# Tokenizer output product turned round: weights held, tokens moving, in two halves; images in pieces

### What is the reference?

```python
def _L0_tok_ref(x, W1, b1, W2, b2, W3, b3):        # x: (4, 64, 56, 56)
    t = _unfold3x3(x)                              # (4, 3136, 576)
    h1 = relu(einsum('bld,dc->blc', t, W1) + b1)   # 64 channels
    s = sigmoid(einsum('blc,cd->bld', h1, W2) + b2)
    return einsum('bld,dc->blc', t * s, W3) + b3   # the "out" product: 576 -> 64

def step(S, inp):                                  # RWKV, one token
    r_t, dec_t, k_t, v_t, kk_t, a_t = inp
    b_t = kk_t * a_t
    sa = einsum('bvk,bk->bv', S, -kk_t)
    S = S * dec_t[:, None, :] + sa[:, :, None] * b_t[:, None, :] + v_t[:, :, None] * k_t[:, None, :]
    o_t = einsum('bvk,bk->bv', S, r_t)
    return (S, o_t)

h = tokenizer(x, ...)
h = h + rwkv(layernorm(h), ...)
h = h + moe(layernorm(h), ...)
h = h + attention(layernorm(h))
h = h + moe1(layernorm(h), ...)
```

### What does the change do?

In the tokenizer the weights become the stationary operand of the out product and the 448 tokens move (`parts`); even chunks are summed in partitions 0 to 63 of a bank, odd ones in 64 to 127. ScalarE copies the bank to SBUF, and one step later four matmuls with two identity matrices below each other (`twice`) add the halves and turn them to rows. The gate logits get a ring of four banks in place of five, since `pa` takes one. The images are loaded in four pieces each, one in each of the first four steps of the image before (the first image's at the start). `finish` and the statistics come a step later, the normed rows have four buffers in place of two, and the turns after the last tile use the banks of the gate logits. In the recurrence, the keyed product goes ahead of the hidden layer with its state part first, and the output's three products are grouped by kind for both halves.

```diff
             def keyed(i, p):
-                pe.wait_ge(s_maskk, 2 * i + 2)
-                pe.wait_ge(s_V, i + 1)
                 wait(pe, s_O, i)
-                for t in range(2):
-                    pe.matmul(pN[:, t, :], PM[:, p, t, 256:384], V[:, p, t, :], start=True, stop=False)
                 pe.wait_ge(s_Z, i + 1)
                 for t in range(2):
                     h = slice(t * D, t * D + D)
-                    m = pe.matmul(pN[:, t, :], FT[h, p, Q * 128:Q * 128 + 128], flat(Z[h, p]), start=False, stop=True)
+                    pe.matmul(pN[:, t, :], FT[h, p, Q * 128:Q * 128 + 128], flat(Z[h, p]), start=True, stop=False)
+                pe.wait_ge(s_maskk, 2 * i + 2)
+                pe.wait_ge(s_V, i + 1)
+                for t in range(2):
+                    m = pe.matmul(pN[:, t, :], PM[:, p, t, 256:384], V[:, p, t, :], start=False, stop=True)
                 m.then_inc(s_pN, 1)
...
-            def out(i, p, t):
-                if t == 0:
-                    pe.wait_ge(s_Z, i + 2)
-                h = slice(t * D, t * D + D)
-                pe.matmul(pO[:, t, :], PM[:, p, t, 384:512], V[:, p, t, :], start=True, stop=False)
-                pe.matmul(pO[:, t, :], PM[:, p, t, 128:256], U[:, t, :], start=False, stop=False)
-                m = pe.matmul(pO[:, t, :], FT[h, p, R * 128:R * 128 + 128], flat(Z[h, p]), start=False, stop=True)
-                if t == 1:
-                    m.then_inc(s_pO, 1)
+            def out_values(i, p):
+                pe.wait_ge(s_Z, i + 2)
+                for t in range(2):
+                    pe.matmul(pO[:, t, :], PM[:, p, t, 384:512], V[:, p, t, :], start=True, stop=False)
+
+            def out(i, p):
+                for t in range(2):
+                    pe.matmul(pO[:, t, :], PM[:, p, t, 128:256], U[:, t, :], start=False, stop=False)
+                for t in range(2):
+                    h = slice(t * D, t * D + D)
+                    m = pe.matmul(pO[:, t, :], FT[h, p, R * 128:R * 128 + 128], flat(Z[h, p]), start=False, stop=True)
+                m.then_inc(s_pO, 1)
...
                 if inv: products(i, p)
+                if state: keyed(*s)
                 if front: hidden(*f)
-                if state: keyed(*s)
...
-                if state: out(*s, 0)
+                if state: out_values(*s)
                 if inv: inner(i, p, 4)
-                if state: out(*s, 1)
+                if state: out(*s)
...
+        RING = 4
-        FIRST_ROWS = ROWS + 1
+        BOUNDS = [0, ROWS + 1, 3 * ROWS + 1, 5 * ROWS + 1, IMG]
+        PIECES = len(BOUNDS) - 1
...
-        STAT_AT = {(t, m): (2 * t + 1) * NT + m + 2 for t in range(2) for m in range(NT)}
+        STAT_AT = {(t, m): (2 * t + 1) * NT + m + 3 for t in range(2) for m in range(NT)}
...
+        bank = lambda t, m: pT if APPLY_AT[t, m] < NTI else pS[group(t, m) % 4]
...
-                    if n % NT == NT - 1 and n // NT + 2 < BATCH:
-                        load_image(n // NT + 2, 0, IMG, s_x[n // NT % 2])
...
+                if n % NT < PIECES and 1 + n // NT < BATCH:
+                    load_piece(1 + n // NT, n % NT)
...
+            def parts(n):
...
+                pe.wait_ge(s_u, NCH * n + NCH)
+                for q in range(NCH):
+                    K = 128 if q < NCH - 1 else CH
+                    p = q % 2 * CH
+                    m = pe.matmul(pa[p:p + CH, 0:TILE], w3[0:K, q, :], u[0:K, n % 2, q, :], start=(q < 2), stop=(q >= NCH - 2))
+                m.then_inc(s_pa, 1)
+
             def out(n):
-                if n == 0:
-                    pe.wait_ge(s_w3, 32)
+                pe.wait_ge(s_oT, n + 1)
                 if n >= 1:
                     pe.wait_ge(s_ev, n)
-                pe.wait_ge(s_u, NCH * n + NCH)
                 for g in range(4):
-                    for q in range(NCH):
-                        K = 128 if q < NCH - 1 else CH
-                        m = pe.matmul(po[0:SUB, g * CH:(g + 1) * CH], u[0:K, n % 2, q, g * SUB:(g + 1) * SUB],
-                                      w3[0:K, q, :], start=(q == 0), stop=(q == NCH - 1))
+                    m = pe.matmul(po[0:SUB, g * CH:(g + 1) * CH], oT[:, g * SUB:(g + 1) * SUB], twice[:, :], start=True, stop=True)
                 m.then_inc(s_out, 1)
...
-                if n < NTI: out(n)
+                if 1 <= n <= NTI: out(n - 1)
+                if n < NTI: parts(n)
...
+            def parts(n):
+                act.wait_ge(s_pa, n + 1)
...
+                act.activation(oT[:, :], pa[:, 0:TILE], ACT.Copy).then_inc(s_oT, 1)
```

More of the change, by code:

```diff
@@ L890, in tokenizer @@
         u = sb("u", [128, 2, NCH, TILE])
+        oT = sb("oT", [128, TILE])
+        twice = sb("twice", [128, CH])
         hst = sb("hst", [SUB, 2, 4, CH])
@@ L894, in tokenizer @@
         sq = sb("sq", [128, GRP, D])
-        xn = sb("xn", [128, 2, GRP, D])
+        XN = 4
+        xn = sb("xn", [128, XN, GRP, D])
         st = sb("st", [128, 4, NT * GRP])
         pc = ps("pc", [128, 512])
-        pS = [ps(f"pS{q}", [128, 512]) for q in range(NCH)]
+        pS = [ps(f"pS{q}", [128, 512]) for q in range(RING)]
+        pa = ps("pa", [128, 512])
         po = ps("po", [128, 512])
@@ L903, in tokenizer @@
         s_split = sem("weights_split")
-        s_first = sem("first_rows_in")
-        s_x = [sem(f"image_in{k}") for k in range(2)]
+        s_x = [[sem(f"image{k}_piece{j}_in") for j in range(PIECES)] for k in range(2)]
         s_st = [sem(f"stored{k}") for k in range(2)]
         s_in = [sem(f"tokens_in{k}") for k in range(2)]
-        s_conv, s_relu, s_low, s_gate, s_sig, s_u, s_out, s_ev = (sem(x) for x in (
-            "conv", "relu", "low_part", "gate_logits", "gates", "gated", "out", "out_copied"))
+        s_conv, s_relu, s_low, s_gate, s_sig, s_u, s_pa, s_oT, s_out, s_ev = (sem(x) for x in (
+            "conv", "relu", "low_part", "gate_logits", "gates", "gated", "parts", "parts_copied", "out", "out_copied"))
         s_mix, s_gs, s_norm, s_sq, s_root, s_xn, s_nT, s_feat, s_shift = (sem(x) for x in (
@@ L916, in tokenizer @@
         STATS = 6
+        LAG = 3
         WEIGHTS_AT = 6
-        STAT_AT = {(t, m): (2 * t + 1) * NT + m + 2 for t in range(2) for m in range(NT)}
+        STAT_AT = {(t, m): (2 * t + 1) * NT + m + 3 for t in range(2) for m in range(NT)}
         ROOTS = [(0, 0, 7), (1, 0, 4), (1, 4, 7)]
@@ L921, in tokenizer @@
         APPLY_AT = {(0, m): ROOT_AT[0] + 1 + m for m in range(NT)}
-        APPLY_AT.update({(1, m): ROOT_AT[1] + 1 + m // 2 for m in range(4)})
+        APPLY_AT.update({(1, m): ROOT_AT[1] + 1 for m in range(4)})
         APPLY_AT.update({(1, m): ROOT_AT[2] + 1 for m in range(4, NT)})
@@ L926, in tokenizer @@
         group = lambda t, m: t * NT + m
+        bank = lambda t, m: pT if APPLY_AT[t, m] < NTI else pS[group(t, m) % 4]
+        last_in = lambda t, m: max([0] + [group(*y) + 1 for y in APPLY_AT if group(*y) < group(t, m) and bank(*y) is bank(t, m)])
         statistics_at = lambda n: [x for x in STAT_AT if STAT_AT[x] == n]
@@ L957, in _, with load_piece @@
         def _(sp):
-            def load_image(b, lo, hi, s):
+            def load_piece(b, j):
+                lo, hi = BOUNDS[j:j + 2]
                 for buf, shift in ((xa, 0), (xa, 1), (xb, 0), (xb, PAD)):
@@ L962, in load_image @@
                     v = buf[p0:p0 + CH, b % 2, o:o + (hi - lo) * PAD].rearrange("p (r c) -> p r c", c=PAD)
-                    sp.dma_start(v[:, :, 0:IMG], x[b][:, lo:hi, :]).then_inc(s, 16)
-            load_image(0, 0, FIRST_ROWS, s_first)
+                    sp.dma_start(v[:, :, 0:IMG], x[b][:, lo:hi, :]).then_inc(s_x[b % 2][j], 16)
+            load_piece(0, 0)
             sp.dma_start(w1[:, :, :], W1p.rearrange("(q p) c -> p q c", p=128)).then_inc(s_w1, 16)
@@ L971, in _ @@
             sp.dma_start(b2s[:, :], b2p.rearrange("(q p) -> p q", p=128), allow_slow_non_contiguous=True).then_inc(s_w2, 16)
-            load_image(0, FIRST_ROWS, IMG, s_x[0])
+            load_piece(0, 1)
             sp.dma_start(w3[:, :, :], W3p.rearrange("(q p) c -> p q c", p=128)).then_inc(s_w3, 16)
             sp.dma_start(b3s[:, :], b3.rearrange("(a c) -> a c", a=1).broadcast_to([SUB, CH])).then_inc(s_w3, 16)
-            load_image(1, 0, IMG, s_x[1])
-            weights_load(sp, w, c, ins, cst, s_win, s_bwz)
+            for p in (0, CH):
+                sp.dma_start(twice[p:p + CH, :], cst["eye"][0:CH, 0:CH]).then_inc(s_w3, 16)
+            for j in range(2, PIECES):
+                load_piece(0, j)
             for n in range(STEPS):
@@ L980, in _ @@
                     sp.dma_start(hA_v[:, n], hst[:, n % 2]).then_inc(s_st[n % 2], 16)
-                    if n % NT == NT - 1 and n // NT + 2 < BATCH:
-                        load_image(n // NT + 2, 0, IMG, s_x[n // NT % 2])
-                for t, m in statistics_at(n + 1):
+                for t, m in statistics_at(n + 2):
                     g, last = group(t, m), (2 * t + 1) * NT + m
@@ L991, in _ @@
```

(86 more changed lines are left out.)

### Where does the old version spend its time?

How to read it: one execution, slowest core, us unless ns; L and a number is a source line. 1 busy time by engine, 2 the same in 40 slices (tenths; PEclk the granted TensorE clock), 3 DMA queues, 4 the chain that set the end, 5 groups by cost and what they waited for, 6 DMA issues and landing times. The chain is left out here.

```text
span 4155.2 us, 74251 instructions
## 1 busy us (share of the span) xinstructions
PE 3808.8 (92%) x22772; PEld 2515.0 (61%) x22772; DVE 3092.4 (74%) x5548; ACT 2780.0 (67%) x5879; POOL 381.7 (9%) x506
## 2 busy tenths in 40 slices
PE   7987899999995899899999999999999999999465
PEld 5766788888875677555555555555555555556365
DVE  3445665666657677788998998999899899898544
ACT  3344454555542666688888888888888888885132
POOL 0000111111111000000000000000000000001757
PEclk8977999999995899999999999999999999997587
DMA  7600000000003000110100000000000000000232
GB/s 91 88 12 19 1 0 0 0 0 0 0 0 79 19 9 1 58 40 0 5 5 0 9 5 0 5 5 5 0 5 5 0 5 5 0 0 22 68 82 64
DMA packets 207746, 73.85 MB, mean 18 GB/s; under 512 B 190705, under 2 KB 200177, under 8 KB 207633
## 3 DMA queue, kind: packets, MB, share of 16 engines
q1 hardware_dynamic: 200400, 61.43, 7.9%
q0 software_dynamic: 7232, 10.95, 0.8%
HBM read 36.65 MB, written 29.33 MB: 16 GB/s over the span
## 5 line engine op out<-in xcount | busy, mean ns | idle before, releaser
L2079 DVE TENSOR_TENSOR D_El<-D_E,D_Eh 128x896 f16<-128x896 f32 x1372 | 1498.2, 1092 | 217.4 <-ACT D_E L2064 193.9
L2064 ACT ACTIVATE D_E<-D_pS 128x896 f32<-128x896 f32 x1372 | 1240.1, 915 | 0.0
L2063 ACT ACTIVATE D_Eh<-D_pS 128x896 f16<-128x896 f32 x686 | 629.0, 917 | 215.6 <-PE D_pO L2041 210.3
L2023 PE MATMUL D_pS<-D_qhi,Fhl 128*128 128x448 f16 x2744 | 744.6, 353 | 6.1 <-DMA D_qlo<-Fhl 6.1
L2041 PE MATMUL D_pO<-D_Eh,ftok 128*128 128x448 f16 x2744 | 743.4, 353 | 1.5 <-DVE D_El L2079 1.5
L2023 PE MATMUL D_pS<-D_qlo,Fhl 128*128 128x448 f16 x2744 | 743.9, 353 | 0.0
L2041 PE MATMUL D_pO<-D_El,ftok 128*128 128x448 f16 x2744 | 743.1, 352 | 0.0
L2077 DVE CAST D_Eh<-D_E 128x896 f16<-128x896 f32 x686 | 425.1, 620 | 0.0
L2023 PEld LDWEIGHTS D_pS<-D_qhi,Fhl 128*128 (+1 forms) x2744 | 268.6, 98 | 257.7 <-DMA D_qlo<-Fhl 6.4
L2041 PEld LDWEIGHTS D_pO<-D_Eh,ftok 128*128 (+1 forms) x2744 | 266.1, 98 | 259.3 <-DVE D_El L2079 9.4
L2023 PEld LDWEIGHTS D_pS<-D_qlo,Fhl 128*128 (+1 forms) x2744 | 268.6, 98 | 251.2 <-issue 1.1
(11 more groups left out here) (339 smaller groups left out, 4998.9 us busy)
## 6 DMA issues: line engine op xcount, KB each, us to landing
expert_rows<-D_zeros SPq DMA_DIRECT2D x32, 265.4 KB
A_xa<-in_x SPq DMA_DIRECT2D x6, 784.0 KB, 11.5
A_xb<-in_x SPq DMA_DIRECT2D x6, 784.0 KB, 15.1
E_rest<-expert_rows SPq DMA_DIRECT2D x24, 146.0 KB
h_tokens<-A_hst SPq DMA_DIRECT2D x28, 112.0 KB, 2.0
A_hin<-h_tokens SPq DMA_DIRECT2D x28, 112.0 KB, 2.8
O_hin<-h_tokens SPq DMA_DIRECT2D x28, 112.0 KB, 2.6
h_rwkv<-O_ho SPq DMA_DIRECT2D x28, 112.0 KB, 2.5
```

What stands on the lines that cost most here:

```text
L2023: m = pe.matmul(pS[:, r % 3, half, 0:QH], keys, q[:, b % 2, half * QH:half * QH + QH], start=(q is qhi), stop=(q is qlo))
L2063: act.activation(Eh[:, r % 3], pS[:, r % 3, :, 0:QH], ACT.Exp, scale=1.0 / (FS * FS))
L2064: act.activation(E[:, r % 3], pS[:, r % 3, :, 0:QH], ACT.Exp, scale=1.0 / (FS * FS), accum_out=den[:, bass.ds(b * U + n, 1)]).then_inc(s_E, 1)
L2079: dve.tensor_tensor(El[:, r % 3], E[:, r % 3], Eh[:, r % 3], ALU.subtract).then_inc(s_lo, 1)
```

### How long did it take before?

| | us | share of the span |
|---|---|---|
| median of 3 runs (4147.67 to 4163.89) | 4161.7 | |
| the profiled execution: its own time | 4157.1 | |
| its span in the profile | 4155.2 | |
| TensorE matmul busy | 3808.8 | 92% |
| VectorE busy | 3092.4 | 74% |
| ScalarE busy | 2780.0 | 67% |

### Faster or slower?

Run time went down by 2.7%.

| | before, us | after, us |
|---|---|---|
| median of the timed runs (4 each) | 4159.2 (4147.67 to 4163.89) | 4046.26 (4030.74 to 4063.4) |
| span of the profiled execution | 4155.2 | 4028.9 |
| first record of the projections (the tokenizer is over) | 382.5 | 297.1 |
| recurrence: first to last start of its first product (`R_bT<-R_FT`, the B part) | 434.1 to 1223.9 = 789.8 | 348.4 to 1110.8 = 762.4 |
| from that last start to the end of the span | 2931.3 | 2918.1 |

The ratio is 0.9733, 95% interval 0.9676 to 0.9791: 113 us less at the median. The profiled span is 126.3 us shorter, and the table says where: 85.4 us in the tokenizer, 27.4 us in the recurrence, 13.2 us in the stages behind, whose code is the same, and 0.3 us between.

A forecast was written before the change was run, and what follows sets the result against it. The prediction took TensorE to bound both changed places, tokenizer and recurrence. Its terms, 45 + 9 + 5 - 4 + 25 = 80 us off 4161.7, gave 4080 us, range 4035 to 4118, with 0.92 for faster by over 0.5%.

The forecast's parts named there:

- The out product: Tokenizer: 3.4 us against 5.03 for TensorE's out product, 1.6 us a tile, 45 us over 28 tiles.
- three slots for four records: Tokenizer's out product: a half's second record runs beside the other half's first, so ten records take about six slots, 2.3 us.
- ScalarE had room for one more copy a tile: Tokenizer: ScalarE gets a copy a tile, VectorE nothing, and both have room; no cost was counted.
- The end: End of the tokenizer: one more late group, about 4 us lost.
- The images: Tokenizer: with images in pieces the image is there in time and the wait of 9.5 us goes; 9 in the sum.
- The turns: Tokenizer's end: four buffers and three banks more save perhaps 5 of the 18.7 us that turns wait for normed rows.
- The recurrence: Recurrence: two lone state products become one pair, 0.4 us, and one width change less, 0.1 us, in 49 steps: 25 us.
- The rival of the forecast: Whole kernel: halves don't overlap, slower clock stays, reordered recurrence waits for the output's store: 4190 us; chance of slower 0.03.

### Why the forecast held, and where its terms were off

The main cause of the 113 us lies in two stages of the two traces: the tokenizer is over 85.4 us earlier and the recurrence is 27.4 us shorter. Within the tokenizer the larger part is not the new product: with the old out product put back into the changed kernel (without ScalarE's copy, and with the finish in its old step) the tokenizer was still over 51.8 us earlier than before. So the images in pieces, the order of the engines' work and the buffers made 51.8 us, and the product 33.6. The median, 4046.26 us, fell into the range of 4035 to 4118 us, but the single terms don't bear that out, and two of the four runs, 4030.74 and 4030.94 us, lie below it. Of 80 us forecast, the product's term was too large, the images' and the turns' far too small, and the errors partly cancelled: that part is luck.

- **The out product, forecast 45 us and a later end of 4, measured 33.6 in all.** That the halves run side by side is shown: ten records of 448 columns take 2.55 us with the halves in turn and 4.05 us when all chunks go to one half, which costs the tokenizer 29.4 us. The overlap is the whole gain, as in one half a step takes 9.57 us and with the old product 9.47. The Trainium skill, "TensorEngine Tiling (Array Packing)", section Performance Considerations, names this swap of the stationary and the moving operand with two column tiles for a moving side of at most 64; the trace agrees, with the 2.55 against 4.05 us. The forecast had the form of the overlap wrong. It let the second record of one half run beside the first of the other, three slots for four records, as it read a group of the recurrence. The trace has whole pairs: the first records of the two halves start 0.007 us apart, then the second ones, so that the eight records of four chunks take 107.77 - 106.11 = 1.66 us, where in one half they take 3.15; the fifth chunk has no partner and takes 0.9 us alone. (The group of the recurrence starts in two pairs too, at 701.50 and 701.66 us, before.) Both pictures give six slots for ten records: the right number was luck.
- A tile's step fell from 9.47 to 7.89 us at the full clock, 1.58 us for a forecast of 1.6. Of that, from the first tile's gates to the last tile's, 291.39 - 253.72 = 37.7 us came through, against the kernel with the old product put back. What the sum missed is that steps then lost time elsewhere: it said that ScalarE had room for one more copy a tile. It has room on average, not at that moment. The gates' fifth chunk needs the bank of the first, now that four banks serve five chunks, and so the first sigmoid. Where ScalarE has nothing but the copy ahead of it, as in the steps at 100 to 116 us, TensorE doesn't wait. It waits 0.45 us where a square for the statistics comes first, 0.50 us where a turn's three feature copies do, and once 2.52 us behind two table loads and a root. ScalarE's timeline of after in a step with a turn (start us, us, line):

```profile
187.53 0.54 ACT L1135 ACTIVATE A_oT<-A_pa 128x448 f32<-128x448 f32 x1 [2.06 <-PE A_pa L1065]
188.12 0.48 ACT L1147 ACTIVATE Z<-A_pT 64x384 f32<-64x384 f32 x1
...
189.41 2.71 ACT L1128 ACTIVATE A_sg<-A_pS,A_b 128x448 f32<-128x448 f32 x5
```

  TensorE's timeline of after in that step, the fifth chunk behind its wait:

```profile
190.09 0.56 PE L1050 MATMUL A_pS<-A_h,A_w 128*64 128x448 f16 x2 [0.50 <-ACT A_sg L1128]
```

  TensorE waits so 15 times, 9.1 us in all; with the old product and four banks there were still 6 such waits, 2.9 us, so 6.2 us came with the product. 28 x 1.58 - 6.2 = 38 us, near the 37.7; smaller differences, such as a new wait of 4.2 us for a weight and a clock of 0.97 for 0.95, about cancel.
- **The end, forecast 4 us later.** From the start of the last tile's gates to the projections it was 382.5 - 340.45 = 42.1 us before, 39.3 with the old product and its finish in the changed kernel, and 297.08 - 253.72 = 43.4 in the changed kernel itself: 4.1 us later with the new product and its later finish, near the forecast, and 37.7 - 4.1 = 33.6.
- **The images, forecast 9 us, measured 32.4.** The forecast took the one wait of 9.5 us that the list of waits puts down to an image. That is the start, where the whole rest of the first image had to land; with the pieces alone in the kernel before, the third tile's gates begin 13.5 us earlier, not 9.5, since the records behind the wait had run at half the clock. The second stall it missed: at 199 us TensorE waited 14.25 us for VectorE, VectorE 16.43 us for token rows, and those stood behind a whole image in the queue. The list names only the last link, VectorE. The pieces alone took that away too, 13.8 us; the remaining 5 us lie in steps that met the slower clock at other places.
- **The turns, forecast 5 us.** The forecast put the gain to the end, by four buffers and the three spare banks. There the end became 42.05 - 39.31 = 2.7 us shorter with the old product, as TensorE no longer waits 5.8 us for ScalarE to empty the one bank of the turns. The larger gain it did not see: **17.6 us** with the one move of VectorE's applying ahead of the finish, put into the kernel before. TensorE had waited 1.05 us for it in each of seven steps, just the finish and the applying that VectorE did once the out product was done. Those waits are 7 us of the 17.6; the rest is time at the slower clock. In the stretch with them the granted clock was 0.78, a mean of 1.0 (2.4 GHz) and 0.5 (1.2 GHz), and a step took 13.7 us where it takes 9.5 with neither turn nor lost clock. The Trainium skill, "TensorE: Matmul & The Clock Gate", section HAM oscillation, says that a loop whose wait in each round is long enough falls back to the slow clock in every round. The trace agrees in part: the clock fell in each of these rounds, and with the waits gone it was 0.87, but it still fell in a stretch without one gap, and in the changed kernel it stayed at 1.00 through six steps with waits of 0.50 us. The runs don't show what decides it.
- The pieces and the move give 32.4 + 17.6 = 50.0 us one by one, and the changed kernel with the old product had 51.8: they nearly add up.
- **The recurrence, forecast 25 us, measured 27.4**; with its old order put back alone it took 789.8 us again. Two lone state products cost 0.42 and 0.41 us, the pair 0.43: 0.40 us a step, as forecast. The rest of the 27.4 / 48 = 0.57 us a step is a net of things that the forecast counted in part. With fewer changes of width the output's part of a step, from 707.00 to 709.46 us before and 660.26 to 662.12 after, is 0.60 us shorter in all, the pair included; four records that take 0.45 us before another 128-wide group take 0.54 before a half one. The Trainium skill, "TensorEngine Tiling (Array Packing)", section Key Properties, says that a change of tiling mode drains TensorE; the 0.09 us agree. The stretch with the keyed product and the hidden layer, whose new order the forecast gave no price, fell from 715.62 - 713.38 = 2.24 us to 652.13 - 650.10 = 2.03. And 0.16 to 0.26 us a step are lost again, where a product of the inverse now starts later behind ScalarE's copy.
- The rival of the forecast, a slower end at 4190 us because the halves don't overlap and the recurrence waits for its store, had no part that came.
- The profiled execution gained another 13.2 us in stages that the change doesn't touch, of which the dense experts have 11.4, at a clock of 1.00 for 0.96. In other kernels the same stages took up to 20.5 us more than before. No run ties this to the change.

### What carries over to other kernels?

If one side of a product is 64 wide, hold that side, let the long one move, and give successive chunks to the two halves in turn; one half alone gained nothing here, a chunk without a partner ran alone, and adding the halves has to be cheaper than the records saved. Look at what a stalled engine's releaser was itself waiting for, as a transfer shows up in the list of waits under the name of the last engine in the chain, and a large load ahead of a small one in the same queue can hold up the engines behind it, here VectorE for 16.4 us and through it TensorE for 14.3. Seven short waits of TensorE, 7 us in all, went with 17.6 us here, as the clock was down around them; other short waits cost no clock. So the order of the engine that feeds TensorE is worth a look before any instruction is made shorter, and the granted clock of the stretch belongs beside the wait.

### What was not expected of the hardware?

- Float32 records of 448 columns that write different halves start in pairs, 0.007 us apart: eight take 1.66 us and in one half 3.15, a ratio of 0.53. With the fifth chunk, which runs alone, ten take 2.55 us and 4.05, 0.63.
- A lone product of 64 rows in the recurrence takes 0.42 us, and two such products, one in each half, take 0.43 us together.
- In the kernel before with the applying moved, TensorE was busy 78.34 of 78.34 us and was granted 0.87: the slow clock came without a gap that the profile shows. In the changed kernel six steps with a wait of 0.50 us in each were granted 1.00.
- Unchanged stages took from 2918.1 to 2951.8 us from one kernel's profiled execution to another's, with the clock of the dense experts; a gain of under 30 us is better read from its own stage than from the whole.
